# Dynamic convolution: where VectorE's add of an even tap product stands, and a third buffer for odd products

### Which function is being tuned?

```python
t = jax.nn.relu(group_norm(d4_1x1(x, w1), gn_gamma, gn_beta, cmid))
tr = t.reshape(b, cmid, 8, h, w)
wgt = jnp.einsum('oi,bighw->boghw', w2, tr) + b2[None, :, None, None, None]
...
xv = d4_1x1(x, w_v)
pats = unfold_patches(xv, k).reshape(b, G, gc, 8, k * k, h, w)
out = (wv * pats).sum(axis=4)
...
x = x + _L1_conv_ref(_gn(x), ...)
```

### What does the change do?

VectorE's add of an even product is issued behind the next product (an odd one, or tap 0 of the second half) and not right behind its own. The product of tap 5 gets a buffer of its own, in the second plane of the normed input, rows of 32 at a pitch of 33. VectorE now waits for GpSimd's add of the odd tap two before, where it waited for the one just before.

```diff
+        def odd_product(m, tap):
+
+            if tap == 5:
+                return inner(m, K - 1)
+            return m.flat_big[:, N:2 * N].rearrange("p (h w) -> p h w", w=W)
...
                 summed = 0
+
+                def add_even(half, i):
+
+                    ve.wait_ge(s_wu[f], i + 1)
+                    chain[0] += 1
+                    o = m.acc[:, half, :]
+                    vec.tensor_tensor(o, o, m.work[:, 3 * N:4 * N], ALU.add).then_inc(s_v, 1)
+                    return chain[0]
+
+                kept = None
                 for i in range(K * TAPS):
                     half, tap = i // TAPS, i % TAPS
                     if i % 2 == 0 and i > 0:
                         yield
-                    o = m.acc[:, half, :]
-                    if tap % 2 == 0:
-                        t = m.work[:, 3 * N:4 * N] if tap else o
+                    by_row = lambda ap: ap.rearrange("p (h w) -> p h w", w=W)
+                    if tap == 0:
+                        t = by_row(m.acc[:, half, :])
+                    elif tap % 2 == 0:
+                        t = by_row(m.work[:, 3 * N:4 * N])
                         wait(ve, s_v, summed)
+                    elif tap == 1:
+                        t = by_row(sums)
+                        wait(ve, s_x2[f], half)
                     else:
-                        t = sums if tap == 1 else product
-                        if tap == 1:
-                            wait(ve, s_x2[f], half)
-                        if tap > 3:
-                            ve.wait_ge(s_xvz[f], 1 + half * (TAPS // 2) + tap // 2)
+                        t = odd_product(m, tap)
+                        ve.wait_ge(s_xvz[f], half * (TAPS // 2) + tap // 2)
                     ve.wait_ge(s_w[f], i + 1)
...
                         op0=ALU.add, op1=ALU.mult).then_inc(s_wu[f], 1)
+                    if kept is not None:
+                        summed, kept = add_even(*kept), None
                     if tap % 2 == 0 and tap > 0:
-                        ve.wait_ge(s_wu[f], i + 1)
-                        chain[0] += 1
-                        summed = chain[0]
-                        vec.tensor_tensor(o, o, t, ALU.add).then_inc(s_v, 1)
+                        kept = half, i
                     if i == TAPS:
                         new_x(0, summed)
+                summed = add_even(*kept)
                 yield
                 new_x(1, summed)
...
-                        sums, product = (m.flat_big[:, i * N:(i + 1) * N] for i in range(2))
+                        sums = m.flat_big[:, 0:N].rearrange("p (h w) -> p h w", w=W)
+                        more = odd_product(m, tap) if tap > 1 else m.x[:, half, :].rearrange("p (h w) -> p h w", w=W)
                         po.wait_ge(s_wu[f], half * TAPS + tap + 1)
                         po.wait_ge(s_xvz[f], 1 + half * (TAPS // 2) + tap // 2)
-                        pool.tensor_tensor(sums, sums, product if tap > 1 else m.x[:, half, :], ALU.add).then_inc(s_xvz[f], 1)
+                        pool.tensor_tensor(sums, sums, more, ALU.add).then_inc(s_xvz[f], 1)
```

More of the change, by code:

```diff
@@ L1132, in side @@
                 ve.wait_ge(s_xvs[f], 4)
-                sums, product = (m.flat_big[:, i * N:(i + 1) * N] for i in range(2))
+                sums = m.flat_big[:, 0:N]
                 def new_x(k, summed):
@@ L1159, in side @@
                     vec.scalar_tensor_tensor(
-                        out=t.rearrange("p (h w) -> p h w", w=W), in0=kernels,
+                        out=t, in0=kernels,
                         scalar=col("b2", half * TAPS + tap), in1=shifted(m.xvp, half, tap // 3, tap % 3, 0, H),
                         op0=ALU.add, op1=ALU.mult).then_inc(s_wu[f], 1)
+                    if kept is not None:
+                        summed, kept = add_even(*kept), None
                     if tap % 2 == 0 and tap > 0:
-                        ve.wait_ge(s_wu[f], i + 1)
-                        chain[0] += 1
-                        summed = chain[0]
-                        vec.tensor_tensor(o, o, t, ALU.add).then_inc(s_v, 1)
+                        kept = half, i
                     if i == TAPS:
                         new_x(0, summed)
+                summed = add_even(*kept)
                 yield
```

### What does the profiler show before the change?

One profiled execution on the slowest core, in us unless ns is written; L12 is line 12 of the kernel. 1 busy time (PEld: TensorE's weight loads), 2 busy tenths in 40 slices (PEclk: granted clock), 3 DMA queues, 4 the chain that ended last, 5 costly groups with the idle time before them and its releaser, 6 DMA issues.

```text
span 599.9 us, 9372 instructions; the slowest of 8 cores (587.2 to 599.9 us)
## 1 busy us (share of the span) xinstructions
PE 444.6 (74%) x3874; PEld 228.4 (38%) x3874; DVE 415.9 (69%) x623; ACT 246.8 (41%) x358; POOL 104.9 (17%) x67
## 2 busy tenths in 40 slices
PE   0899779766658688778489972767988859763495
PEld 0366332211122253435256430222664445342484
DVE  2301328999999786379997999999997877952001
ACT  2422441011131553357960954448829546241000
POOL 5100124354314100101010302030020010044000
PEclk9999988977686798799785995578999989997689
DMA  8999940000000000021351344957587597888751
GB/s 252 346 355 353 348 157 0 1 0 0 1 1 2 0 1 0 1 77 64 158 178 28 71 103 94 325 125 218 144 223 222 135 250 149 227 227 218 235 186 73
DMA packets 86876, 83.21 MB, mean 139 GB/s; under 512 B 59312, under 2 KB 68528, under 8 KB 86064
## 3 DMA queue, kind: packets, MB, share of 16 engines
q1 hardware_dynamic: 85152, 79.28, 45.1%
q10 hardware_dynamic: 1296, 2.75, 1.4%
q0 software_dynamic: 384, 0.56, 0.5%
HBM read 35.72 MB, written 46.86 MB: 138 GB/s over the span
## 4 chain that ended last, share of the span: by engine, by line
DVE 37%; PE 31%; issue 12%; ACT 12%; SPq 4%; DMA 2%; POOL 2%; POOLq 0%; DVEq 0%; ACTq 0%
PE ps L914 7%; PE ps L697 6%; DVE hats_spread L1476 5%; PE ps L942 4%; DVE work L1159 3%; DVE xp_qx L1092 3%; PE ps L956 3%; DVE work L1167 3%; DVE partial L1476 3%; PE ps L723 2%; SPq L640 2%; DVE hats_spread L1466 2%; PE ps L868 2%; DVE big L1476 2%; ACT hats_spread L1621 2%
## 5 line engine op out<-in xcount | busy, mean ns | idle before, releaser
L914 PE MATMUL ps<-hats_spread,cst 64*64 64x384 f32 (+1 forms) x504 | 62.6, 573 | 17.4 <-DVE hats_spread L1476 12.0
L772 PE MATMUL ps<-work,early_weights 64*64 64x512 f32 x288 | 51.5, 833 | 25.0 <-DVE near_samp L1159 10.1
L914 PE MATMUL ps<-partial,cst 64*64 64x384 f32 (+1 forms) x252 | 51.7, 546 | 19.2 <-DVE big L1476 13.3
L914 PEld LDWEIGHTS ps<-hats_spread,cst 64*64 64x64 f32 x504 | 23.0, 148 | 50.9 <-issue 24.5
L1524 DVE SCALAR_TENSOR_TENSOR big<-ps,cols,big 128x256 f32<-128x256 f32 x8 | 3.5, 479 | 54.6 <-PE ps L957 54.6
L1816 ACT ACTIVATE near_samp<-ps 128x512 f32<-128x512 f32 x16 | 9.6, 599 | 72.5 <-PE ps L942 72.5
L914 PEld LDWEIGHTS ps<-partial,cst 64*64 64x64 f32 x252 | 17.6, 143 | 47.7 <-issue 20.4
L956 PE MATMUL ps<-near_samp,wout 128*128 128x256 f32 x128 | 33.3, 405 | 3.1 <-ACT near_samp L1816 3.1
L772 PEld LDWEIGHTS ps<-work,early_weights 64*64 64x64 f32 x288 | 10.6, 165 | 63.4 <-DVE work L1159 19.0
L1476 DVE TENSOR_TENSOR hats_spread<-hats_spread 128x1344 f32<-128x1344 f32 x21 | 32.3, 1552 | 2.9 <-PE ps L914 2.6
L1167 DVE TENSOR_TENSOR work<-work 128x1024 f32<-128x1024 f32 x16 | 33.1, 2071 | 0.5
(11 more groups left out here) (355 smaller groups left out, 989.6 us busy)
## 6 DMA issues: line engine op xcount, KB each, us to landing
taps_dram<-hats_spread SPq DMA_DIRECT2D x13, 1152.0 KB, 17.7
band<-taps_dram SPq DMA_DIRECT2D x44, 288.0 KB
taps_dram<-partial SPq DMA_DIRECT2D x52, 192.0 KB, 3.4
taps_dram<-om SPq DMA_DIRECT2D x20, 192.0 KB, 4.5
img_dram<-hats_spread SPq DMA_DIRECT2D x2, 1344.0 KB, 26.0
wdw<-img_dram SPq DMA_DIRECT2D x18, 128.0 KB, 3.5
work<-taps_dram SPq DMA_DIRECT2D x8, 288.0 KB
band<-taps_dram SPq DMA_DIRECT2D x22, 96.0 KB
```

What stands on the lines that cost most here:

```text
L772: mm = pe.matmul(ps[g * SIDE:(g + 1) * SIDE, 4 + 2 * (i % 2) + h - 4 * f, :], w2x[rows_in, i // TAPS, i % TAPS, g * SIDE:(g + 1) * SIDE], ...
L914: mm = pe.matmul(ps[turned(x, a), 4 + a, to], ident[rows_in, rows_in], planes[rows_in, j, source], start=(k == 0 and j == 1), stop=(step = ...
```

### How long did it take before?

| what | value |
|---|---|
| time before, median of 3 runs | 597.92 us |
| span of the profiled execution (slowest core) | 599.9 us |
| spans of the eight cores | 587.2 to 599.9 us |
| VectorE busy over the span | 415.9 us (69%) |
| TensorE matmuls busy | 444.6 us (74%) |
| GpSimd busy | 104.9 us (17%) |
| 90.9 to 136.0 us (image 0's taps): VectorE / TensorE / GpSimd busy | 43.50 / 35.91 / 20.33 us of 45.1, granted clock 0.86 |
| 136.0 to 195.0 us (image 1's taps, from its second): VectorE / TensorE / GpSimd busy | 57.51 / 40.12 / 21.39 us of 59.0, granted clock 0.74 |
| share of the chain that ended last: line 1159 / line 1167, output `work` | 3% / 3% |
| idle of TensorE before the matmuls of line 772 | 25.0 us |

### Faster or slower?

Change in run time: -0.49%.

The changed kernel takes 596.88 us, the median of 20 runs, against 599.36 us for the kernel before over as many runs beside it. The ratio is 0.9951, 95% interval 0.9929 to 0.9973, so about 2.9 us faster (599.36 x 0.0049), with 1.6 to 4.3 us inside the interval. A few runs in which one die ran at a lower clock are left out of the ratio.

The account below looks back on a forecast made before the run. VectorE was taken to bound the tap loops, busy 101.0 of 104.1 us. Shorter adds take 11 to 12 us off its sum, less 3 to 4 us for TensorE and returning waits: 8 us less, 590 us, range 584 to 597.

Parts of the forecast that it names:

- VectorE's add would start first and be short: Tap loops: the moved add waits for nothing, starts about 0.16 us before GpSimd's and takes 1.22 us, GpSimd's about 3.3.
- the last add of each image: End of each image's taps: this add still follows its own product and stays near 2.2 us.
- A pair of taps: Tap loops on VectorE: two products of 1.27 us and an add of 1.22 us, 3.75 us in place of 4.71.
- The rival: Tap loops: GpSimd wins the simultaneous start, fourteen adds grow by about 1.3 us, some 615 us; slower had 0.07.
- The third buffer would keep GpSimd's delay from VectorE: Tap loops: GpSimd's add ends some 3.4 us after the odd product, before the next add at 3.6 us.
- I take off 3 to 4 us for that and for waits that come back later: Tap loops: deduction from the 11 to 12 us leaving VectorE's sum, for TensorE's 3.57 us or more per pair and returning waits.
- the collision: Tap loops: VectorE's add waits for GpSimd's, 2.29 us against 1.22 undisturbed; 13.5 us of waits in sixteen adds.

### Why was the prediction right about the add and wrong about what is given back?

The change issues VectorE's add of an even tap product one product later, at the moment when GpSimd starts its own add, and gives the product of tap 5 a third buffer. "The stage" below is the time from the first tap product of image 0 to the last new x of image 1, a mean over the eight cores: 104.2 us before, 99.2 us after.

**VectorE's add would start first and be short: right.** It had been expected that a moved add takes 1.22 us and GpSimd's 3.3. Measured were 1.22 us, with 0.15 to 0.17 us of head start, and 3.07 to 3.28. The sixteen adds fell from 33.7 to 20.9 us, 12.8 us less, where 11 to 12 had been forecast; 0.5 us of the excess is the last add of each image, which took 1.95 us and not 2.2. A pair of taps lasts 3.64 us where nothing stands between, forecast 3.75: the forecast added up durations that overlap by up to 0.1 us each. The rival, that GpSimd wins the start and each moved add takes 3.5 us, did not come: no add took over 1.95 us. The Trainium skill, "SBUF — State Buffer", section "Who interferes with whom", says that VectorE and GpSimd share a pair of SBUF ports as an exclusive lock, that issue order decides who blocks, and that the other blocks for the whole instruction; by that rule 0.17 us of head start suffices, and the trace agrees: with GpSimd's add cut to 4 columns it still took 1.11 us behind VectorE's, and 0.20 elsewhere.

**The third buffer would keep GpSimd's delay from VectorE: right, and without it most of the gain is lost.** With the order changed and the old two buffers, the stage took 103.0 us, against 99.2 with the third buffer and 104.2 before, and the kernel's ratio to the one before was 1.0026 (0.9989 to 1.0064).

**The step that failed is the deduction: "I take off 3 to 4 us for that and for waits that come back later".** "That" was TensorE, which might need longer than a pair of taps now lasts. The stage gave 7.8 us back, not 3 to 4: 12.8 us less in the adds, 5.0 less in the stage. I looked for the price at TensorE, and idle time for it rose by only 0.5 us. The main cause is that GpSimd's add, pushed behind VectorE's, is now under way when the other image's next instructions come up on VectorE, and these are held until it ends. Three short ones, which take 0.15 us undisturbed, took 2.13 to 2.31 us and ended within 0.03 us of GpSimd's add; short instructions rose from 5.7 to 10.4 us in sum, depthwise taps and others by 1.8.

A smaller part is idle time for GpSimd, up by 1.3 us. It is one wait of the other image for a small GpSimd result behind an undelayed GpSimd add; VectorE's add used to fill that wait and now comes later.

That the holds cost time, and aren't just time that would be waited anyway, two runs show. With GpSimd's add issued in four quarters, nothing else touched, the short instructions fell to 5.1 us, the stage to 95.6 us and the kernel's ratio to the one before from 0.9951 to 0.9925 (0.9890 to 0.9961; the two intervals overlap, the stages don't). With GpSimd's add cut to 4 of its 1024 columns (the rest of the sums left out), the short instructions fell to 2.8 us and the stage to 88.2 us, with 2.3 us of idle time for TensorE: TensorE was not what kept the stage at 99.

I had priced the collision for the add alone; its rows showed how the add lies against GpSimd's instruction, and the same reading was due for each instruction that comes up in the 2.3 us behind it. The trace of the kernel before already showed a GpSimd add delayed to 3.27 us by VectorE, from 138.46 to 141.73 us, and behind it a VectorE add held to 1.94 us:

```profile
140.88 1.94 DVE L1167 TENSOR_TENSOR work<-work 128x1024 f32<-128x1024 f32 x1
```

**The total: 8 us less forecast (590), 2.9 us less measured (1.6 to 4.3).** The stage explains 3 of the 5 us by which I missed. The remaining 2 us, between 5.0 in the stage and 2.9 in the timed runs, are not settled. In the profiled pair the lead lasts to the end, 4.5 to 5.4 us at every point compared. But the changed kernel's profiled execution was a short one: its cores took 587.7 us in the mean, and 589.7 in the mean of the 18 runs behind its ratio. The kernel before took 593.2 in its profile and 592.8 in the mean of the 27 such runs with every core on record, taken beside the experiments. So the mean core, too, gained only some 3 us, and the 2 us are not an effect of timing the slowest core. Nor are they the clock: the mean granted clock is 0.886 in the runs of both kernels. Other kernels with stages shortened by 0.7 and 1.2 us came out at 1.0034 and 1.0026. No run tells what takes these 2 us.

### What carries over to other kernels?

When two engines hold SBUF against each other, changing the order doesn't remove the wait; it chooses who waits, and what stands behind both. Lay the delayed instruction's new span over everything the first engine issues in it, the short instructions of other streams above all, and give the delayed engine a buffer so that nothing waits for its later end. If bystanders are still held, issuing the long instruction of the engine with slack in pieces shortens each hold, here from 2.3 to 0.7 us. The pieces together take longer, though, so the buffer is needed all the more: in the kernel before, with the old order and no third buffer, the same splitting gave a ratio of 1.0034 (1.0007 to 1.0060). And look at what the moved instruction used to cover: where it filled a wait, the wait comes back as idle time, here 1.3 us.

### What did the runs show of the hardware?

- The recorded duration of a held instruction contains its wait: an instruction of one column took 2.30 us and one of two columns 2.13 us beside a GpSimd add, where such instructions take 0.15 us alone. A busy VectorE was in part a waiting one.
- Not only instructions with two tensor inputs in SBUF are held. A `tensor_scalar` on one tensor of 128x2 with constants (L1075) took 2.13 us and ended with GpSimd's add. The product with one input in PSUM and one in SBUF took 1.27 to 1.28 us in all places, and the statistics over PSUM (L1049, 0.68 us beside a GpSimd add) weren't held either. The Trainium skill, "SBUF — State Buffer", section "Who interferes with whom", names both, `tensor_scalar` among those that can take the shared pair (in a mode with two ports; which mode an instruction ran in, no trace here shows) and instructions with at most one SBUF input otherwise as free of it; the trace agrees.
- Splitting GpSimd's add of 1024 columns (2.35 us) into four of 256 (0.73 us each) costs 0.44 us (2.79 - 2.35), and VectorE gets in between them: its instruction of one column took 0.68 us and not 2.30, and a quarter that follows one of VectorE's instructions took up to 1.71 us.
- With the other image's places moved, TensorE was busy 1.31 of 4 us on the slowest core, its granted clock in the next 4 us was 0.50 (the 1.2 GHz level), and four matmuls took 3.76 us. On core 1, as little busy at the same point (1.33 of 4 us, 106.2 to 110.2), the clock stayed at 1.00 (2.4 GHz), and the same four took 1.96 us. The same wait can so cost more on one core than on another.
